# Four graph layers: the fourth layer's sums kept with node columns and features in partitions

**Profile.** One profiled execution on the slowest core, in us unless ns is written; L12 is line 12 of the kernel. 1 busy time (PEld: TensorE's weight loads), 2 busy tenths in 40 slices (PEclk: granted clock), 3 DMA queues, 4 the chain that ended last, 5 costly groups with the idle time before them and its releaser, 6 DMA issues.

```text
span 4216.7 us, 32712 instructions
## 1 busy us (share of the span) xinstructions
PE 2432.8 (58%) x9418; PEld 1746.0 (41%) x9418; DVE 2864.7 (68%) x4332; ACT 1201.1 (28%) x3002; POOL 2737.6 (65%) x2799
## 2 busy tenths in 40 slices
PE   1200038788600003888883077777725988979998
PEld 1100037777500002656562055555513777753333
DVE  8893035666580003999998877777776887868887
ACT  1000023333430002444443244444413343421111
POOL 3777777777777777776660176666505777746776
PEclk7555579999855556888886577777767999985556
DMA  6011023333630001333344222222532333351010
GB/s 181 9 26 52 8 51 111 103 111 103 104 114 12 5 5 28 99 90 98 94 94 98 83 77 91 91 92 92 82 126 91 102 108 100 109 91 30 26 35 27
DMA packets 200536, 321.45 MB, mean 76 GB/s; under 512 B 83898, under 2 KB 166698, under 8 KB 199971
## 3 DMA queue, kind: packets, MB, share of 16 engines
q1 hardware_dynamic: 112848, 265.61, 17.8%
q0 software_dynamic: 82368, 21.64, 8.1%
q10 hardware_dynamic: 5140, 32.09, 2.0%
HBM read 66.90 MB, written 252.21 MB: 76 GB/s over the span
## 4 chain that ended last, share of the span: by engine, by line
POOL 39%; DVE 24%; issue 19%; PE 14%; ACT 2%; DMA 1%; SPq 1%; POOLq 0%; DVEq 0%
POOL rows L478 21%; POOL edges_by_dst L462 9%; POOL edges_by_src L462 9%; DVE work L1219 8%; PE psX L720 6%; PE psK L563 5%; DVE natD L1244 3%; DVE psX L1249 3%; PE psX L625 2%; DVE natS L1354 1%; DVE psX L1265 1%; DVE h L1105 1%; ACT work L830 1%; PE psK L700 1%; DVE psX L1102 1%
## 5 line engine op out<-in xcount | busy, mean ns | idle before, releaser
L478 POOL DMA_INDIRECT rows<-table,rec x1792 | 1692.2, 944 | 996.5 <-issue 522.8
L563 PE MATMUL psK<-work 128*128 128x224 f32 x3584 | 974.2, 429 | 518.3 <-DVE work L1197 292.5
L563 PEld LDWEIGHTS psK<-work 128*128 128x128 f32 x3584 | 816.0, 236 | 704.4 <-issue 646.8
L1219 DVE SCALAR_TENSOR_TENSOR work<-work,keep,psK 128x224 f32<-128x224 f32 x1792 | 800.9, 447 | 109.6 <-PE psK L563 52.1
L830 ACT ACTIVATE work<-iota,rec 128x128 f32<-128x128 f32 x1792 | 546.0, 391 | 575.4 <-PE psK L563 358.1
L543 PE MATMUL psX<-keep,ident 128*128 128x256 f32 x2648 | 636.3, 388 | 0.0
L543 PEld LDWEIGHTS psX<-keep,ident 128*128 128x128 f32 x2648 | 520.9, 197 | 63.0 <-issue 1.5
L462 POOL DMA_INDIRECT edges_by_dst<-natD,pos x391 | 374.6, 958 | 184.2 <-issue 127.0
L462 POOL DMA_INDIRECT edges_by_src<-natS,pos x391 | 374.4, 958 | 127.3 <-issue 127.3
L1197 DVE TENSOR_TENSOR work<-at_hi,psX 128x1792 f32<-128x1792 f32 x224 | 452.2, 2019 | 6.2 <-ACT psX L872 0.4
L636 PE MATMUL psX<-ident,rows 128*128 128x128 f32 x168 | 49.7, 296 | 657.0 <-DMA rows<-table,rec 657.0
(11 more groups left out here) (149 smaller groups left out, 2478.4 us busy)
## 6 DMA issues: line engine op xcount, KB each, us to landing
scan<-work SPq DMA_DIRECT2D x224, 896.0 KB
rows<-table,rec POOLq DMA_INDIRECT x1792
table<-h ACTq DMA_DIRECT2D x28, 896.0 KB, 3.6
work<-scan SPq DMA_DIRECT2D x168, 112.0 KB, 2.0
rec<-edges_by_dst SPq DMA_DIRECT2D x112, 84.0 KB, 1.9
natD<-scan SPq DMA_DIRECT2D x56, 112.0 KB, 2.0
edges_by_dst<-natD,pos POOLq DMA_INDIRECT x391
edges_by_src<-natS,pos POOLq DMA_INDIRECT x391
```

The source lines that it names most:

```text
L478: pool.indirect_dma_start(out=rows[k][:, u * D:(u + 1) * D], out_offset=None, in_=table.ap(), in_offset=bass.IndirectOffsetOnAxis(ap=rec[k ...
L563: nc.tensor.matmul(psK[:, o:o + BW], at_lo[par][:, t * P:(t + 1) * P], spread[par][:, t * BW:(t + 1) * BW], start=True, stop=True)\
L1219: V.scalar_tensor_tensor(acc[par][:, t * BW:(t + 1) * BW], was, keep[s][:, bass.ds(q * G + t, 1)], psK[:, o:o + BW], ALU.mult, ALU.add).th ...
```

**Starting point.**

| what | us |
|---|---|
| median of 3 runs (4215.5 to 4219.84) | 4219.57 |
| the profiled execution, its own time | 4218.45 |
| its span in the trace | 4216.7 |
| TensorE matmuls busy | 2432.8 (58%) |
| VectorE busy | 2864.7 (68%) |
| ScalarE busy | 1201.1 (28%) |
| GpSimd busy | 2737.6 (65%) |

**Reference program.**

```python
h = relu(layernorm(x)); x = x + L0(h, edge_weight)       # messages h[src] * edge weight * weight
h = relu(layernorm(x)); x = x + L1(h, edge_attr_2)       # 4 x 4 hat functions, a 16x16 matrix for each
h = relu(layernorm(x)); x = x + L2(h, edge_attr_8)       # two directions, plus the node's own h @ Wr + bias
h = relu(layernorm(x)); x = x + L3(h, edge_attr_8)

def L3(h, a):
    m = silu(einsum('ei,ej,ijh->eh', h[col], a, W_msg_tp) * norm_msg_tp) @ W_msg_lin * norm_lin
    agg = segment_sum(m, row, num_segments=N)
    u = silu(einsum('ni,nh,ihk->nk', h, agg, W_upd_tp) * norm_upd_tp) @ W_upd_lin * norm_lin
    return h + u
```

**Modification.** The fourth layer's tile sums are made with the operands exchanged: `spread` is stationary, half a block (7 node columns x 16 features, 112) at a time, and `at_lo` moves, so that a tile comes out as 112 x 256. The running sum and its copy in memory (`scan_by_column`) take that shape. The last stage loads it and uses it as the stationary operand with 112 rows; the transposes (`sum_rows`) and ScalarE's copies (`copy_sums`) of it are dropped, its buffers are placed anew, and it has two load buffers instead of one. Besides, the fourth layer no longer has `spin` matmuls, the third layer's `root_products` are put ahead of `upper_sums`, and `W4` is built after the third layer's node stage instead of before it.

```diff
@@ -11,6 +11,7 @@
 BC = 14
 NB = COLS // BC
 BW = BC * D
+HB = BW // 2
 CH = 112
 NCH = COLS // CH
 CW = CH * D
@@ -92,6 +93,8 @@
         rec_by = [nc.dram_tensor("edges_by_dst", (P * T, FD), f32),
                   nc.dram_tensor("edges_by_src", (P * T, FS), f32)]
         scan = [nc.dram_tensor(f"scan{s}", (P, T * BW), f32) for s in range(2)]
+
+        scan_by_column = nc.dram_tensor("scan_by_column", (HB, T * 2 * P), f32)
         x = sb("x", [P, COLS * D])
         h = sb("h", [P, COLS * D])
@@ -186,15 +189,17 @@
         rootT = late(4 * P)
         rootH = late(2 * P)
         W4 = W1
-        uA, tA = prod[:, 0:CW], prod[:, 0:CW]
+        uA = prod[:, 0:CW]
         assert nat_at <= NAT * FD, nat_at
         sq2 = natS[:, 0:CW]
         small2 = natS[:, 4096:4096 + 4 * CH]
         wide = [natS[:, i * 1024:(i + 1) * 1024] for i in range(4)]
-        rt = work[:, 0:2 * CW]
-        tC, tD = work[:, 2 * CW:3 * CW], work[:, 3 * CW:4 * CW]
-        halves = [work[:, 4 * CW + i * 512:4 * CW + (i + 1) * 512] for i in range(4)]
+        sums_in = [work[0:HB, i * 2048:(i + 1) * 2048] for i in range(2)]
+        siluT, tC = work[:, 4096:4096 + CW], work[:, 4096 + CW:4096 + 2 * CW]
+        tD = natD[:, 2048:2048 + CW]
+        halves = [prod[:, i * 512:(i + 1) * 512] for i in range(4)]
+        acc_by_column = [natS[0:HB, i * 2048:(i + 1) * 2048] for i in range(2)]
         psK = ctx.enter_context(nc.psum_tensor("psK", [P, 2048], f32))
         psX = ctx.enter_context(nc.psum_tensor("psX", [P, 2048], f32))
@@ -380,6 +382,10 @@
                     def keep_run(k, g):
                         sp.wait_ge(e["run"], G * g + G)
+                        if l == 3:
+                            sp.dma_start(scan_by_column.ap()[:, g * 2048:(g + 1) * 2048], acc_by_column[k % 2])\
+                                .then_inc(run_out[k % 2], 16)
+                            return
                         sp.dma_start(scan[l % 2].ap()[:, bass.ds(g * (G * BW), G * BW)], acc[k % 2])\
                             .then_inc(run_out[k % 2], 16)
@@ -416,12 +422,13 @@
                                 sp.wait_ge(nd[l + 1]["took" if l else "mixed"], c - 1)
                             to, signal = tin[c % 2], nd[l + 1][f"load{c % 2}"]
                         else:
-                            if c >= 1:
-                                sp.wait_ge(up["filled"], bank_T(c - 1, 3) + 1)
-                            to, signal = tA, up["loadA"]
+                            if c >= 2:
+                                sp.wait_ge(up["prod"], (c - 1) * QUADS)
+                            to, signal = sums_in[c % 2], up[f"load{c % 2}"]
+                        whole, w = (scan[l % 2], BW) if l < 3 else (scan_by_column, 2 * P)
                         for j in range(0, PER):
                             t = sp.value_load(last[s][0:1, bass.ds(j + c * PER, 1)], min_val=0, max_val=T - 1)
-                            sp.dma_start(to[:, bass.ds(j * BW, BW)], scan[l % 2].ap()[:, bass.ds(t * BW, BW)])\
+                            sp.dma_start(to[:, bass.ds(j * w, w)], whole.ap()[:, bass.ds(t * w, w)])\
                                 .then_inc(signal, 16)
         @block.gpsimd
@@ -559,6 +566,14 @@
                 def sums_of(q, tiles):
                     par = q % 2
                     for t in tiles:
+                        if l == 3:
+                            for half in range(2):
+                                o = t * 2 * P + half * P
+                                k = nc.tensor.matmul(psK[0:HB, o:o + P],
+                                                     spread[par][:, t * BW + half * HB:t * BW + (half + 1) * HB],
+                                                     at_lo[par][:, t * P:(t + 1) * P], start=True, stop=True)
+                            k.then_inc(e["summed"], 1)
+                            continue
                         o = t // 2 * 512 + t % 2 * BW
                         nc.tensor.matmul(psK[:, o:o + BW], at_lo[par][:, t * P:(t + 1) * P],
                                          spread[par][:, t * BW:(t + 1) * BW], start=True, stop=True)\
@@ -641,19 +656,19 @@
                     if n == 4:
                         for m in range(2, 4):
                             late_product(g, m)
+                        if l == 2:
+                            root_products(i, k, first)
                         if not first:
                             upper_sums(g)
-                        if l == 2:
-                            root_products(i, k, first)
                         if not first:
                             lower_sums(g)
                         if l == 1:
                             spin(4)
                     elif not first:
-                        sums(i, k, 0, second)
-                        spin(4)
-                        sums(i, k, 1, second)
-                        spin(6)
+                        for half in range(2):
+                            sums(i, k, half, second)
+                            if l == 0:
+                                spin(4 + 2 * half)
                 for k in range(RING):
                     group(0, k, k == 0, k == 1)
@@ -674,15 +689,6 @@
                     pe.wait_ge(up["emptied"], n - 3)
                 return (n % 4) * 512
-            def sum_rows(c, j):
-                pe.wait_ge(up["loadA"], c * (16 * PER) + 16 * PER)
-                o = next_bank(bank_T(c, j))
-                b0, nb = PARTS[j]
-                for b in range(nb):
-                    k = nc.tensor.transpose(psK[:, o + b * P:o + (b + 1) * P], tA[:, (b0 + b) * P:(b0 + b + 1) * P],
-                                            ident[:, :])
-                k.then_inc(up["filled"], 1)
-
             def silu_rows(c, j):
                 pe.wait_ge(up["silu"], 2 * c + (1 + j // 2))
                 o = next_bank(bank_S(c, j))
@@ -698,35 +704,33 @@
                 b0, nb = PARTS[j]
                 for b in range(nb):
                     k = nc.tensor.matmul(psK[:, o + b * P:o + (b + 1) * P],
-                                         rt[:, CW + (b0 + b) * P:CW + (b0 + b + 1) * P], Wfin, start=True, stop=True)
+                                         siluT[:, (b0 + b) * P:(b0 + b + 1) * P], Wfin, start=True, stop=True)
                 k.then_inc(up["filled"], 1)
-            def step(c, first, last_one):
+            def step(c, first):
                 for q in range(QUADS):
                     if not first:
                         if q in (1, 2, 6, 7):
                             silu_rows(c - 1, (1, 2, 6, 7).index(q))
                         if q in (9, 10, 12, 13):
                             step_update(c - 1, (9, 10, 12, 13).index(q))
-                    if not last_one and q in (16, 18, 20, 22):
-                        sum_rows(c + 1, (16, 18, 20, 22).index(q))
-                    if q in (0, 8, 14, 22):
-                        pe.wait_ge(up["emptied"], bank_T(c, (0, 8, 14, 22).index(q)) + 1)
+                    if q == 0:
+                        pe.wait_ge(up[f"load{c % 2}"], (c // 2 + 1) * (16 * PER))
                     if not first or q >= 2:
                         pe.wait_ge(up["used"], c * QUADS + (q - 1))
-                    for j in range(2):
-                        b, m = q // 2, 2 * (q % 2) + j
-                        two = slice(32 * m, 32 * m + 32)
-                        k = nc.tensor.matmul(psQ[q % 2][:, j * 512:(j + 1) * 512], rt[two, b * P:(b + 1) * P],
-                                             W4[two, m * 512:(m + 1) * 512], start=True, stop=True)
+
+                    for at in range(2):
+                        n = 4 * q + 2 * at
+                        for m, wide_by in ((n, 2),) if n // 7 == (n + 1) // 7 else ((n, 1), (n + 1, 1)):
+                            o = at * 512 + (m - n) * 256
+                            k = nc.tensor.matmul(psQ[q % 2][:, o:o + wide_by * 256],
+                                                 sums_in[c % 2][:, m // 7 * P:(m // 7 + 1) * P],
+                                                 W4[0:HB, m % 7 * 256:(m % 7 + wide_by) * 256], start=True, stop=True)
                     k.then_inc(up["prod"], 1)
-            for j in range(4):
-                sum_rows(0, j)
-            step(0, True, False)
-            for c in range(1, NCH - 1):
-                step(c, False, False)
-            step(NCH - 1, False, True)
+            step(0, True)
+            for c in range(1, NCH):
+                step(c, False)
             for j in range(4):
                 silu_rows(NCH - 1, j)
             for j in range(4):
@@ -943,24 +941,15 @@
                     move(c - 1, 3)
                     for j in range(4):
                         take_update(c - 1, j)
-                if not last_one:
-                    copy_sums(c + 1, 0)
-                    copy_sums(c + 1, 1)
                 if not first:
                     act.wait_ge(up["done"], c)
                 silu(c, 0)
                 if not first:
```

(41 more changed lines are left out.)

**Forecast.** Bounds differed by stretch: VectorE's wait, then gathers, in the third layer; gathers in the fourth; TensorE and VectorE in the last stage. 4219.6 - 70 + 10 - 22 = 4138 us, range 4085 to 4205.

**Outcome.** Faster: a run takes 2.8% less time than it did.

| | before | after |
|---|---|---|
| median, us | 4219.36 (4 runs, 4215.5 to 4219.84) | 4097.78 (4 runs, 4095.39 to 4103.19) |
| ratio after to before | | 0.9716, 95% interval 0.9699 to 0.9732 |
| span of the profiled execution, us | 4216.7 | 4101.5 |

The kernel became 121.6 us faster (2.8%). The two traces, 115.2 us apart, say where. The table goes by marks that both have: the first and last of the third layer's reductions (L1265 before, L1263 after), of the fourth layer's (L1277, L1275) and of the last stage's multiplies (L1354, L1356).

The account below looks back on a forecast made before the run.

Parts of the forecast that it names:

- its three terms: Third layer 70 us saved, fourth layer 10 us lost, last stage about 22 us gained.
- 70 us forecast: Third layer: root products ahead of half the sums end VectorE's 130.8 us wait; 70 us saved.
- waits for the sums, which now come later: Third layer: with TensorE's clock at 0.78, some of at most 95 us turns into these waits, leaving 70 us.
- The bound: Third layer: groups can't beat the gathers, 10 us against 11.7 us a group; at most 95 us saved.
- 10 us lost: Fourth layer: at the gathers' pace, with a lower clock, twice the weight loads and a longer running sum; 10 us lost.
- 22 us forecast: Last stage: a third of transposes and evictions go, 112-row matmuls may bring full clock; about 22 us gained.
- Both of its terms: Last stage: 1024 columns take TensorE 1.83 us at full clock, VectorE's pair takes 1.89 us.
- The other side that the prediction named: Last stage: clock stays at 0.57, four node columns take 3.2 us instead of 2.0, 4370 us; slower had 0.11.

**Why the prediction was right, and where its sizes missed.**

Predicted were 4138 us, 4085 to 4205; measured 4097.8. The side and the range hold, and the likeliest time was 40 us too high, by two of its three terms.

**The main cause: TensorE's root products of the third layer were moved ahead of the sums that VectorE doesn't need yet.** The prediction saw this in 130.8 us of VectorE's idle time, 2.3 us in each of 56 groups, and was right. With that reordering alone the old kernel went from 4220.0 to 4123.9 us, 96.2 us; with it taken out of the new kernel, all the rest of the change brought 25.8 us. The wait fell to 15.4 us.

**The size of that term was the largest miss: 70 us forecast, 93.5 us measured in the layer (95.8 with the reordering alone).** The step that failed is that waits for the sums, which now come later, would take some of the gain. They are mostly hidden: VectorE still has its reduction (1.42 us) and the spreading (2.02 us) to do before the running sum needs the sums, and in a group of the trace all sums end at 2613.0 us and the running sum starts at 2614.25 us. Where such waits did come up they cost nothing that shows: with 7.6 us of them in 13 cases, after the change, the layer took 563.1 us, and with 21.3 us in 20 cases, with the reordering alone, 560.8 us. The prediction took them off the most that the gathers allow, but VectorE had 130.8 us of wait to give, more than that, and in the layer it still is idle for 53 of 563 us (before 149 of 657). The granted clock in the layer also rose, from 0.78 to 0.84, instead of staying.

**The bound was right in kind: the groups can't be quicker than the gathers.** Eight gathers at 1.25 us are 10.0 us; the groups went from 11.94 to 10.24 us. The prediction gave 95 us as the most, from 11.7 us a group by a count of instructions; by the reductions it was 11.94 us, which allows 107 us. GpSimd's own waits for edge records, 95.6 us in the layer before, are gone. VectorE is 91% busy there now, which could make it look like the new limit. Without the bias addition it did 14.2 us less in 450, and the kernel stayed at the same ratio to the kernel before (0.9714 without it, 0.9716 with it). So 2.3 us of removed wait brought 1.7 us a group, and GpSimd's issue of gathers took the rest.

**The fourth layer: 10 us lost were forecast, 6.0 were gained.** The operations changed as foreseen (the running sum from 447 to 481 ns, the clock from 0.99 to 0.84), but the step from these costs and the clock to time failed, although the prediction itself had the layer at the gathers' pace and VectorE with 98 us to spare in 500: GpSimd starts 401 instructions in 500 us before, after, and with the spin matmuls put back at clock 1.00, and that run takes 553.6 us in the layer where the new kernel takes 554.2. The spins were neither a cost nor a help. The 6 us themselves sit at the layer's end: before the change the last gather lands 14.4 us after it starts, and after it 7.5 us. From the start of the last gather to the last reduction the two kernels with the old sums (before the change, and with the reordering alone) take 17.6 and 16.4 us, the five kernels traced with the new sums 10.1 to 12.2 us. Which part of the new sums does that (the running sum is stored as 112 rows of 8 KB a group instead of 128 of 7 KB) wasn't tried and stays open.

**The last stage: 22 us forecast, 22.9 measured, in part by luck.** Both of its terms were a little high. The 1024 columns of four node columns were put at 1.83 us of TensorE; at full clock they take 1.71 (four loads 0.43 us apart). VectorE's pair was put at 1.89, the sum of two durations; its starts are 1.73 us apart, because one begins before the other's recorded end. Both kernels run at that pace where TensorE has nothing else to do. So 195 steps at 1.89 us would be 369 us, near the 373.6 us measured, but these are 337 us at 1.73 and 36 us of gaps that no term of the prediction named. The gaps are where TensorE has transposes and products between: 10.1 us of them went with the dropped transposes, and those at the silu's transposes fell from 27.9 to 8.6 us, while those at the products after the silu stayed at 18 us. The granted clock rose from 0.57 to 0.99 in the same stage; how much of the 19.3 us is its doing wasn't tried apart. VectorE's wait for the products fell by 29.6 us in all, and 6.8 us came back as a wait for GpSimd.

Before the change two 32-row matmuls of 512 columns ran together, four trace instructions in 2.08 us, in a stage with a clock of 0.57. The Trainium skill, "TensorE: Matmul & The Clock Gate", section "Part 3: Packing small matmuls — row/col tiling", says that matmuls on different row groups of the array overlap; the trace agrees, as one after the other two such matmuls take 3.41 us at 1.2 GHz (measured with the new kernel's products cut to 32 rows). The change gives that overlap up; at the upper clock the same columns take 1.71 us one after the other.

**The other side that the prediction named rests on a real cost, and its condition didn't come about.** It was: the clock stays down in the last stage and the time is 4370 us. With the last-stage products cut to 32 of their 112 rows, same count and columns, the granted clock was 0.50 throughout and the kernel took 4473.4 us in one run. That is 375.6 us over the new kernel; the rival's price was too small, since it took 0.57 of full clock for the level and left the transposes out of TensorE's share. The cut also left five sevenths of the moving columns all zeros, so that fewer rows alone bring the clock down is likely, by the 0.57 of the kernel before, but not shown apart.

**What to carry to other kernels.**

Look in a diff for every move, not for what its name says: here four lines of order in a stage that the title leaves out brought four fifths of the gain. When an engine waits for a small product, see what stands ahead of it in the producing engine's queue and when that work's own reader needs it; if the reader has other work of its own to do first, the swap costs little. The gain is then capped by the next limit of the stage, which a busy share doesn't name: take a little work off the engine that looks full, and if the time doesn't move, that engine isn't the limit.

**What the runs showed of the hardware.**

- A TensorE that is never idle can stay at the lower clock: with 32-row matmuls one after the other (five sevenths of their moving columns all zeros) it was busy for 720.0 of 720 us at granted clock 0.50 (1.2 GHz), and with 112-row ones of the same columns it had 0.99 (nearly all at 2.4 GHz) at 370.8 of 390 us. With 32-row products two at a time and no column all zeros, before the change, it had 0.57 at 372.6 of 390 us. Heights between weren't tried, nor zeros alone. The Trainium skill, "TensorE: Matmul & The Clock Gate", section "What's actually happening", says of the clock gate that "activity releases the throttle" and that it goes by how busy the array has been; by TensorE's busy time in the trace alone this doesn't hold for the first of these runs.
- Granted clock is not time. In the fourth layer it was 0.84 without and 1.00 with filler matmuls, and the layer took 554.2 and 553.6 us, since gathers at 1.25 us each set its pace.
- In the fourth layer's new sums a 128-column float32 matmul (two instructions with a load each) takes 0.12 us an instruction at full clock: 16 of them in 1.91 to 2.00 us. The old 224-column ones took 8 in 1.68 us. So four tiles cost 0.2 to 0.3 us more of TensorE with twice the loads; the layer, at the gathers' pace, took no longer by it (560.2 us before, 554.2 after).
